# Input rows loaded in two halves over two DMA queues

### Which function is being tuned?

```python
x = _layernorm(x + _L0_attn_ref(x, w_qkv, w_conv, w_fc, b_fc))
x = _layernorm(x + _L0_xattn_ref(x, ctx_1024, ctx_1024))
x = _layernorm(x + _L0_ffn_ref(x, gate_w, w1, b1, w2, b2))

# in _L0_attn_ref
qkv = x @ w_qkv                                    # x (8, 128, 128), w_qkv (128, 3072)
q, k, v = jnp.split(qkv, 3, axis=-1)
q_l = q.reshape(b, H, M, l, DH).sum(axis=3) / l    # landmarks, M = 32, l = 4
k_l = k.reshape(b, H, M, l, DH).sum(axis=3) / l
...
attn2_inv = moore_penrose_inverse(attn2)           # six iterations
out = attn1 @ attn2_inv @ (attn3 @ v)
```

### What does the change do?

The load of the input rows is cut into two halves of four sequences, each with a semaphore of its own. The second half and the query weights are issued from ScalarE's queue, ahead of ScalarE's first work; the first half and all other loads stay on SyncE's queue in their old order. TensorE waits for the first half before block 0 and for the second before block 4 (HB is 4).

```diff
-        in_x, in_wq, in_wk, in_wv = sem("in_x"), sem("in_wq"), sem("in_wk"), sem("in_wv")
+        in_x0, in_x1, in_wq, in_wk, in_wv = sem("in_x0"), sem("in_x1"), sem("in_wq"), sem("in_wk"), sem("in_wv")
...
         @block.sync
         def _(sp):
 
-            sp.dma_start(x_sb[:], x.rearrange("b n d -> n b d")).then_inc(in_x, 16)
-            sp.dma_start(wqkv[:, 0:1024], w_qkv[:, 0:1024]).then_inc(in_wq, 16)
+            sp.dma_start(x_sb[:, 0:HB, :], x[0:HB].rearrange("b n d -> n b d")).then_inc(in_x0, 16)
             sp.dma_start(wqkv[:, 1024:2048], w_qkv[:, 1024:2048]).then_inc(in_wk, 16)
...
             pe.wait_ge(ident_ready, 1)
-            pe.wait_ge(in_x, 16)
-
             for b in range(B):
+                if b % HB == 0:
+                    pe.wait_ge(in_x1 if b else in_x0, 16)
                 i = tr(bank[b // 4][:, P * (b % 4):P * (b % 4 + 1)], x_sb[:, b, :], ident[:])
...
         @block.scalar
         def _(act):
+            act.dma_start(x_sb[:, HB:B, :], x[HB:B].rearrange("b n d -> n b d")).then_inc(in_x1, 16)
+            act.dma_start(wqkv[:, 0:1024], w_qkv[:, 0:1024]).then_inc(in_wq, 16)
+
             for i in range(2):
                 act.wait_ge(xl_ready, i + 1)
```

### What did one profiled run look like?

One profiled execution on the slowest core, in us unless ns is written; L12 is line 12 of the kernel. 1 busy time (PEld: TensorE's weight loads), 2 busy tenths in 40 slices (PEclk: granted clock), 3 DMA queues, 4 the chain that ended last, 5 costly groups with the idle time before them and its releaser, 6 DMA issues. The chain is left out here.

```text
span 206.0 us, 11325 instructions
## 1 busy us (share of the span) xinstructions
PE 179.6 (87%) x4970; PEld 156.8 (76%) x4970; DVE 128.1 (62%) x379; ACT 94.6 (46%) x256; POOL 70.3 (34%) x139
## 2 busy tenths in 40 slices
PE   0999987999999974699999699999999899999940
PEld 0978965867666563599999588999798888999940
DVE  0424997599995263279998425342669943887770
ACT  2424951599677511134343135523243528566720
POOL 6270000666547000000000007301112771688884
PEclk9999999999999997579999999999999999999996
DMA  5943000000000000000000000004960656787300
GB/s 181 372 135 114 3 0 0 3 10 0 0 3 0 3 6 3 3 3 0 0 0 5 3 3 3 3 3 143 354 107 0 184 166 187 236 208 225 108 1 4
DMA packets 15106, 14.34 MB, mean 70 GB/s; under 512 B 1334, under 2 KB 11473, under 8 KB 15075
## 3 DMA queue, kind: packets, MB, share of 16 engines
q1 hardware_dynamic: 14339, 12.83, 21.5%
q0 software_dynamic: 736, 1.06, 1.5%
HBM read 11.82 MB, written 2.53 MB: 70 GB/s over the span
## 5 line engine op out<-in xcount | busy, mean ns | idle before, releaser
L638 PE MATMUL banks<-V 32*32 32x64 f32 x1536 | 34.7, 234 | 6.4 <-issue 5.0
L644 PE MATMUL banks<-MM,WT 32*32 32x64 f32 (+1 forms) x1536 | 33.9, 231 | 3.1 <-issue 3.1
L638 PEld LDWEIGHTS banks<-V 32*32 32x32 f32 x1536 | 31.3, 109 | 6.8 <-issue 6.5
L644 PEld LDWEIGHTS banks<-MM,WT 32*32 32x32 f32 x1536 | 30.0, 108 | 5.8 <-issue 5.8
L971 ACT ACTIVATE V<-banks 128x512 f32<-128x512 f32 x20 | 11.9, 597 | 28.0 <-PE banks L644 28.0
L1170 DVE SCALAR_TENSOR_TENSOR MM<-V,banks 128x512 f32<-128x512 f32 x20 | 13.7, 687 | 15.2 <-PE banks L638 15.1
L375 POOL MEMSET WT<- 128x1950 f32 x1 | 1.7, 1734 | 59.7 <-PE banks L644 59.7
L1037 ACT ACTIVATE GG<-banks,b1T 128x128 f32<-128x128 f32 x60 | 16.9, 378 | 1.7 <-PE banks L867 1.7
L421 POOL DMA_INDIRECT out_x<-qkl,number_u x15 | 15.7, 1046 | 3.2 <-issue 3.2
L847 PE MATMUL banks<-E,GG 128*128 x120 | 16.1, 277 | 0.5 <-ACT GG L1037 0.5
L867 PE MATMUL banks<-qkl,GG 128*128 128x128 f32 x120 | 15.6, 276 | 0.0
(11 more groups left out here) (219 smaller groups left out, 422.6 us busy)
## 6 DMA issues: line engine op xcount, KB each, us to landing
GG<-in_L_ffn_w SPq DMA_DIRECT2D x15, 256.0 KB, 3.5
wqkv<-in_L_attn_w_qkv SPq DMA_DIRECT2D x3, 512.0 KB, 5.3
Tt<-padded_taps SPq DMA_DIRECT2D x1, 1024.0 KB, 6.5
sorted_tokens<-WT SPq DMA_DIRECT2D x1, 975.0 KB, 13.6
GG<-in_L_ffn_b SPq DMA_DIRECT2D x15, 64.0 KB, 3.9
WT<-sorted_tokens SPq DMA_DIRECT2D x1, 585.0 KB, 5.1
x_sb<-in_x SPq DMA_DIRECT2D x1, 512.0 KB, 4.0
wfc<-in_L_attn_w_fc SPq DMA_DIRECT2D x1, 512.0 KB, 6.8
```

What stands on the lines that cost most here:

```text
L638: return mm(bank[c % 2][quad(q), 64 * n:64 * n + 64], V[quad(q), g, 0, :], V[quad(q), g], start=True, stop=True)
L644: return mm(bank[2 + c % 2][quad((q + 2) % 4), 64 * n + w:64 * n + 64], Q[quad(q), g, :], MM[quad(q), g, 1 if last else 0:2, :], start=Tru ...
```

### What were the times without the change?

| what | before |
|---|---|
| time, median of 3 runs (lowest to highest) | 213.33 us (208.44 to 213.64) |
| time of the profiled execution | 207.72 us |
| its span | 206.0 us |
| TensorE matmul busy, share of the span | 179.6 us, 87% |
| VectorE busy | 128.1 us, 62% |
| ScalarE busy | 94.6 us, 46% |
| `x_sb` load, issue to landing | 4.0 us |
| `wqkv` loads (three), issue to landing, median | 5.3 us |

### What was predicted before the run?

The prediction took the kernel's start to be bound by waiting for bytes, with DMA engines full. A 0.3 us gain against 0.6 us lost, net at most +0.6 us, was taken as no change: about 213.0 us, range 207.5 to 215.0.

### Faster or slower?

The edit cost 1.3% of the run time.

The changed kernel is slower by 1.3%: the ratio of its runs to those of the kernel before is 1.0129, 95% interval 1.0066 to 1.0193, about 2.7 us (0.0129 x 210.18). Ten runs each gave medians of 212.68 us after (209.98 to 214.02) and 210.18 us before (208.23 to 218.78); the ratio is formed from undisturbed runs alone, and the profiled execution after, 213.21 us, is one of the longer ones of its kernel, so a second trace of the same kernel (210.96 us) is read further down.

A forecast was written before the change was run, and what follows sets the result against it.

The forecast's parts named there:

- No bandwidth from a second queue: Loads at the start: DMA engines already full at 308 and 411 GB/s, so a second queue only changes who is served first.
- Rows earlier by 0.3 us: Start of the row transposes: first half of the rows lands earlier, 0.3 us taken as gained of some 0.8 us possible.
- Query weights at 7.3 us, 0.6 us lost: Before the query-weight transposes: weights share with key weights, land about 7.3 us; TensorE stands instead of going on at 6.66.
- ScalarE's issues free, the table load behind them: ScalarE at the start: two issues cost nothing, its first copy coming after 6.7 us, if ahead of its 1.28 us table load.
- the strongest way to slower: Table load ahead of ScalarE's issues, loads 1.3 us later still, plus one more low-clock stretch of 2.3 us: about 217.5 us.
- Net at most +0.6 us on a path that is dense afterwards: Whole kernel: the net loss at the start is at most 0.6 us, 0.3%, with the path behind it dense.
- No change, hidden by the spread: Whole kernel: effect far below the runs' spread, 208.44 to 213.64 us, put down to low-clock stretches; within 2% chance 0.80.

### Why was the prediction wrong?

The main cause of the slowdown: the query weights, moved to ScalarE's queue, land at about 7.7 instead of 6.0 us, because they start late, behind the second half of the rows, and then share the DMA engines with key and value weights; TensorE stands 1.48 us, and after that stop it stays longer at its low clock level. With the query weights alone put back on SyncE's queue, the rows still split over two queues, the time was that of the kernel before (ratio 0.9976, interval 0.9925 to 1.0027, against 1.0129, interval 1.0066 to 1.0193, for the whole change).

Point by point:

- **No bandwidth from a second queue: right.** The DMA engines moved 404 GB/s at a share of 1.00 while TensorE stood, 411 at 1.01 in the kernel before. The Trainium skill, page "DMA: Bandwidth & Descriptors", section "Issuing engines are not separate DMA queues", says the same: transfers started by different engines run on the same 16 DMA engines and interleave. The trace of the changed kernel agrees with it: 0.81 MB of the one queue and 0.52 MB of the other between 4.5 and 7.7 us.
- **Rows earlier by 0.3 us: right in kind, too small.** TensorE began 0.56 us earlier, at 4.37 us. As forecast, nothing of it was left: it only made the wait behind it longer.
- **Query weights at 7.3 us, 0.6 us lost: right mechanism, too small.** They came at about 7.7 us, and their transposes began 1.13 us late (7.79 against 6.66). The estimate let them share evenly with the key weights from the start and finish with them. The even share was right (0.54 and 0.52 MB from 4.5 to 7.0 us), the start was not: by 4.5 us ScalarE's queue had moved its half of the rows and no query weights, while SyncE's had moved its half and 0.22 MB of key weights. So 0.76 MB of key and, by their order, value weights went ahead of or beside the query weights, and not the 0.52 MB of the key weights alone.
- **ScalarE's issues free, the table load behind them: right.** The load ran from 1.93 us and the first copy came at 6.2 us, so the strongest way to slower that was named did not occur.
- **"Net at most +0.6 us on a path that is dense afterwards": the step that failed.** It counted the wait as lost time alone, as if the work behind it kept its length; a term for TensorE's clock was missing. The next work is eight products that form the landmarks (means of the queries and keys over groups of four rows), and behind them come small 32x32 products. Behind the stop the eight products took 5.73 us in one trace and 4.55 us in another, 3.62 us before, with records of 634 ns instead of 379, and the small products began 3.61 and 2.42 us late. With seven useless transposes put into the gap the weights were as late, but the eight products took 3.62 us again, and the small ones began 1.20 us late. So about 1.2 us are lateness, and 1.2 to 2.4 us are the low clock after it. In all three traces with a stop of 1.48 us or more these eight products ran long (5.73, 4.55 and 4.29 us), and in the three without one they took 3.62 us. The times go with it (ratio 1.0055 with the gap filled, 1.0129 without), though their intervals overlap; it is the traces that separate the two, and the kernel with the filled gap was traced once.
- **No change, hidden by the spread: wrong.** The spread of single runs was taken for the limit of what can be seen. Ten runs a side resolved 1.3%. That the forecast of 213.0 us lies near the measured median of 212.68 us is luck: it was built on 213.33 us, the median of three runs, and ten runs of the kernel before had a median of 210.18 us.

Not all of the 2.7 us need lie at the start. The mean granted clock of a run tells of later stretches only, as the granted clock reads 1.00 over the first 70 us of every trace here. With the query weights back on SyncE's queue it was 0.965 to 0.968 in all ten runs; in the runs of the changed kernel behind the ratio 1.0129 it was 0.952 to 0.969. Among the runs at 0.966 or more, three of the changed kernel took 211.0 us on average and six of the kernel before 209.0. By these few runs some 2.0 us come from the start and the rest from longer low-clock stretches later; why those were longer, no run here settles. Nor are such stretches the whole of the spread, which the forecast put down to them: at 0.965 to 0.968 the ten runs still lay between 207.23 and 210.24 us.

The kernel before had shown the warning: its row transposes took 421 ns a record, and the last of the query transposes, the same form, 272 ns. TensorE worked from 4.93 us without a stop and was at the high level for all of its landmarks. The Trainium skill, page "TensorE: Matmul & The Clock Gate", Part 1, says that an idle TensorE is held at 1.2 GHz and rises to 2.4 GHz only after sustained work. The traces agree as far as they go: the records shorten only after TensorE has worked for a while, and the 634 ns of a 128x256 record behind the stop are what such a record takes at a granted clock of 0.50 later in the trace of the changed kernel.

That lateness and not the second queue is to blame was shown from the other side too: with all loads on SyncE's queue, rows whole, and the query weights merely issued after key and value weights, TensorE stood 1.73 us, the landmarks took 4.29 us and the kernel was slower by 1.4% (interval 0.6% to 2.2%, four runs).

### What carries over to other kernels?

While the DMA engines are full, as here at 404 to 411 GB/s, a second queue does not speed loads up, it reorders them: ask for each load which other bytes will now go by ahead of it, and keep what TensorE needs next alone at the front. A wait early in a kernel can cost more than its length, as it did here, if TensorE has not reached its high clock level yet; price the work behind the wait with durations from either level. Splitting a load to start sooner gained nothing here, because the next load was not there when the split's work ended; with that load in time the 32x32 products began 0.65 us earlier, which the times do not resolve.

### What did the runs show of the hardware?

The granted clock of the view by stretch reads 1.00 in the first 70 us of every trace here, although in the changed kernel nine landmark records there are as long as at a granted 0.50 (634 against 379 ns). Near the start of these traces, the durations of equal records tell the level, not that column.

The moment of the rise after a stop varies between executions of one kernel: with the same gap of 1.48 us, the landmark records shortened at about 13.4 us in one trace and 11.2 us in the other, and the eight products took 5.73 and 4.55 us.

Two queues with large loads shared the DMA engines almost evenly (0.54 and 0.52 MB from 4.5 to 7.0 us). Still the key weights, second on their queue, needed about 5.1 us and the query weights, second on the other and issued at the same 1.31 us, about 6.4 us: the half of the rows in front of them landed 3.8 us after its issue, the one in front of the key weights after 3.4 us, and by 4.5 us the key weights were 0.22 MB ahead. Why no query weights had moved by then, no run here settles.
